# Two PSUM banks for the first attention's scores, and a bank of its own for the maxima rows

**Profile.** One profiled execution on the slowest core, in us unless ns is written; L12 is line 12 of the kernel. 1 busy time (PEld: TensorE's weight loads), 2 busy tenths in 40 slices (PEclk: granted clock), 3 DMA queues, 4 the chain that ended last, 5 costly groups with the idle time before them and its releaser, 6 DMA issues.

```text
span 987.7 us, 22438 instructions
## 1 busy us (share of the span) xinstructions
PE 875.0 (89%) x8350; PEld 538.7 (55%) x8457; DVE 717.2 (73%) x1955; ACT 513.9 (52%) x1201; POOL 383.7 (39%) x729
## 2 busy tenths in 40 slices
PE   5887878987579888998999999999999999899996
PEld 2444545443234444335555666766666676577654
DVE  3776766676567877657999888888888888733566
ACT  3566657666224343436666665555555555432542
POOL 3543445444334554442333333332333332300185
PEclk8998989999779999999999999999999999999999
DMA  7323322320000000002676766555555666600011
GB/s 261 101 82 81 67 54 66 89 29 7 2 1 1 1 1 1 1 1 41 121 120 117 112 99 103 96 104 97 95 99 103 98 104 95 119 3 1 1 44 43
DMA packets 210428, 65.64 MB, mean 66 GB/s; under 512 B 203008, under 2 KB 206608, under 8 KB 210192
## 3 DMA queue, kind: packets, MB, share of 16 engines
q1 hardware_dynamic: 210320, 64.19, 33.3%
HBM read 17.92 MB, written 4.19 MB: 22 GB/s over the span
## 4 chain that ended last, share of the span: by engine, by line
PE 53%; DVE 21%; issue 7%; POOL 6%; DMA 6%; ACT 6%; SPq 1%; POOLq 0%; DVEq 0%; ACTq 0%
PE bank L417 12%; PE bank L418 11%; PE bank L416 10%; DMA att<-w_lo 5%; PE bank L760 3%; PE bank L762 3%; PE bank L761 3%; DVE nm L1230 3%; PE bank L543 3%; DVE w_lo L1254 2%; ACT scr L895 2%; DVE scr L1172 2%; ACT att L941 2%; POOL scr L1714 2%; PE bank L464 2%
## 5 line engine op out<-in xcount | busy, mean ns | idle before, releaser
L985 ACT ACTIVATE att<-att,nm 128x512 f32<-128x512 f32 (+3 forms) x256 | 141.5, 553 | 104.1 <-DVE nm L1243 102.7
L416 PE MATMUL bank<-w_hi,scr 128*128 128x256 bf16 (+1 forms) x566 | 169.4, 299 | 6.1 <-DVE scr L1172 3.1
L417 PE MATMUL bank<-w_lo,scr 128*128 128x256 bf16 (+1 forms) x575 | 173.1, 301 | 1.9 <-issue 1.8
L418 PE MATMUL bank<-w_hi,scr 128*128 128x256 bf16 (+1 forms) x572 | 171.9, 301 | 0.1
L895 ACT ACTIVATE scr<-bank 128x256 bf16<-128x256 f32 (+3 forms) x208 | 110.2, 550 | 112.1 <-PE bank L762 43.0
L1230 DVE TENSOR_REDUCE nm<-bank 128x1 f32<-128x512 f32 (+3 forms) x256 | 110.3, 483 | 44.0 <-PE bank L488 44.0
L1243 DVE CUSTOM_DVE_ANT_0 att<-bank,consts 128x512 f32<-128x512 f32 (+3 forms) x256 | 113.4, 483 | 15.0 <-PE bank L418 15.0
L941 ACT ACTIVATE att<-bank 128x512 f32<-128x512 f32 (+1 forms) x192 | 90.9, 528 | 61.3 <-PE bank L527 60.6
L1749 POOL TENSOR_SCALAR wqkv_hi<-att,rr 128x512 bf16<-128x512 f32 (+3 forms) x128 | 66.0, 535 | 140.2 <-DVE rr L1260 140.2
L1172 DVE TENSOR_TENSOR scr<-bank,scr 128x256 bf16<-128x256 f32 (+1 forms) x144 | 75.1, 535 | 48.2 <-ACT scr L895 48.2
L1749 POOL TENSOR_SCALAR w_hi<-att,rr 128x512 bf16<-128x512 f32 (+3 forms) x128 | 66.0, 535 | 104.6 <-DVE rr L1260 104.6
(11 more groups left out here) (177 smaller groups left out, 2107.4 us busy)
## 6 DMA issues: line engine op xcount, KB each, us to landing
scr<-wall_in SPq DMA_DIRECT2D x19, 512.0 KB, 4.7
x_tok<-x_tok_in SPq DMA_DIRECT2D x1, 2048.0 KB, 10.2
v_by_token<-scr SPq DMA_DIRECT2D x16, 128.0 KB, 1.8
scr<-v_by_token SPq DMA_DIRECT2D x16, 128.0 KB, 3.2
scr<-x_t_in SPq DMA_DIRECT2D x3, 512.0 KB, 6.0
out<-x_tok SPq DMA_DIRECT2D x3, 512.0 KB, 2.7
scr<-wqkv_in SPq DMA_DIRECT2D x2, 384.0 KB, 3.4
att<-w_hi SPq DMA_TRANSPOSE x32, 3.3
```

Source lines behind the costliest of these rows:

```text
L416: pe.matmul(out, l_hi, r_hi, start=start, stop=False, skip_group_check=check)
L417: pe.matmul(out, l_hi, r_lo, start=False, stop=False, skip_group_check=check)
L418: return pe.matmul(out, l_lo, r_hi, start=False, stop=stop, skip_group_check=check)
L985: last = act.activation(at, at, ACT.Exp, bias=nm[:, j % 2, qt:qt + 1], scale=-1.0, accum_out=rs[:, j % 2, qt:qt + 1])
```

**Timings so far.**

| what | before |
|---|---|
| median of 3 runs | 989.48 us (987.34 to 991.6) |
| profiled execution, its time and its span | 989.61 us, 987.7 us |
| TensorE, VectorE, ScalarE, GpSimd busy, whole span | 89%, 73%, 52%, 39% |
| 40 to 235 us (slots of the first attention) waits: `ACT att L941 <- PE bank L527` | 54.0 us in 34 |
| same stretch: `DVE nm L1230 <- PE bank L488` | 40.6 us in 45 |
| 140 to 190 us: PE, DVE, ACT, POOL busy | 42.99, 35.85, 29.87, 22.04 us |
| 190 to 235 us: PE, DVE, ACT, POOL busy | 38.70, 32.70, 31.53, 21.64 us |

**Computes.**

```python
Q = (x @ Wq.T).reshape(b, h, t, d)
K = (x @ Wk.T).reshape(b, h, t, d)
V = (x @ Wv.T).reshape(b, h, t, d)
scores = jnp.einsum('bhqd,bhkd->bhqk', Q, K)
scores = jnp.where(causal, -jnp.inf, scores)
weights = jax.nn.softmax(scores / jnp.sqrt(jnp.float32(d)), axis=-1)
ctx = jnp.einsum('bhqk,bhkd->bhqd', weights, V)
```

**Change tried.** The scores use banks 0 and 1 by turns, so that head h of a chunk always goes to bank h and waits for the reduction of the same head in the chunk before. The maxima rows go to bank 2. They wait for the copy of the maxima rows before, and no longer for the stack and values that shared their bank; the stack no longer waits for the copy of the maxima rows. The next stage, which uses bank 2 too, waits for the last of these copies.

```diff
             def l0_stack(g, which):
                 tok = (q_tok, k_tok)[which][g % 2]
-                hold(pe, a["qt"], 2 * g - 2 + which)
...
-                out = [bank[(6 * p + 2 * chunk + h) % 3] for h in range(2)]
+                out = [bank[h] for h in range(2)]
...
-                                hold(pe, a["max"], 6 * p + 2 * chunk + h - 2)
+                                hold(pe, a["max"], 6 * p + 2 * chunk + h - 1)
...
             def l0_row_maxima(p):
                 g, j = divmod(p, 2)
-                if j == 1:
-                    pe.wait_ge(a["vt"], min(g + 3, NT))
-                    pe.wait_ge(a["stk"], min(g + 2, NT))
-                else:
-                    pe.wait_ge(a["stq"], min(g + 2, NT))
+                hold(pe, a["qt"], p)
                 pe.wait_ge(a["spl"], p + 1)
-                pe.matmul(bank[7][:, :], ident_b[:, :], q_stack[g % 2][:, ds(j * TOK, TOK)], ...
+                pe.matmul(bank[2][:, :], ident_b[:, :], q_stack[g % 2][:, ds(j * TOK, TOK)], ...
                 for qt in range(TT):
-                    last = pe.matmul(bank[7][:, qt * P:(qt + 1) * P], m_cols[p % 2][:, qt, :], ident_b[:, :],
+                    last = pe.matmul(bank[2][:, qt * P:(qt + 1) * P], m_cols[p % 2][:, qt, :], ident_b[:, :],
...
                             pe.wait_ge(a["max"], 6 * NP)
+                            pe.wait_ge(a["qt"], NP)
...
-                copy(q_max[p % 2], bank[7][:, :]).then_inc(a["qt"], 1)
+                copy(q_max[p % 2], bank[2][:, :]).then_inc(a["qt"], 1)
...
-                        last = dve.tensor_reduce(nm0[:, p % 2, h, qt:qt + 1], bank[n % 3][:, col:col + w], AX.X,
+                        last = dve.tensor_reduce(nm0[:, p % 2, h, qt:qt + 1], bank[n % 2][:, col:col + w], AX.X,
```

More of the change, by code:

```diff
@@ L496, in l0_row_maxima @@
                 g, j = divmod(p, 2)
-                if j == 1:
-                    pe.wait_ge(a["vt"], min(g + 3, NT))
-                    pe.wait_ge(a["stk"], min(g + 2, NT))
-                else:
-                    pe.wait_ge(a["stq"], min(g + 2, NT))
+                hold(pe, a["qt"], p)
                 pe.wait_ge(a["spl"], p + 1)
-                pe.matmul(bank[7][:, :], ident_b[:, :], q_stack[g % 2][:, ds(j * TOK, TOK)], start=True, stop=False,
+                pe.matmul(bank[2][:, :], ident_b[:, :], q_stack[g % 2][:, ds(j * TOK, TOK)], start=True, stop=False,
                           skip_group_check=True)
                 for qt in range(TT):
-                    last = pe.matmul(bank[7][:, qt * P:(qt + 1) * P], m_cols[p % 2][:, qt, :], ident_b[:, :],
+                    last = pe.matmul(bank[2][:, qt * P:(qt + 1) * P], m_cols[p % 2][:, qt, :], ident_b[:, :],
                                      start=False, stop=True, skip_group_check=True)
```

**Effect.** The edit hardly moved the run time (-0.2%).

| | before | after |
|---|---|---|
| median of 20 runs each | 989.86 us (987.34 to 992.84) | 987.72 us (986.17 to 989.86) |
| ratio | | 0.998, 95% interval 0.9971 to 0.9989 |
| profiled execution, its span | 987.7 us | 985.0 us |
| TensorE, VectorE, ScalarE, GpSimd busy | 89%, 73%, 52%, 39% | 90%, 73%, 52%, 39% |
| 16 KB instruction fetches (queue q8) | 68 | 67 |

The change is worth 2.1 us, 0.2%. A second set of 10 runs of after gave 0.9991 (0.9979 to 1.0004), an interval that takes in no gain at all, so the size of the gain is known to a microsecond or so at best.

The account below looks back on a forecast made before the run. No engine is full; a chain between TensorE, ScalarE and VectorE bounds the first attention. Even slots gain some 2 us, odd slots 0, the fill loses about 1: 1 to 2 us gained of 989.5, so 988.5 us, range 982 to 996.

Parts of the forecast that it names:

- Even slots: First attention, even slots: 0.23 us given back at the stack, about 0.1 us delay; some 2 us gained over 16 groups.
- Odd slots: First attention, odd slots: VectorE took up chunk 1's scores at 198.10 anyway, earlier stack gives almost nothing; counted 0.
- The rival: First attention, odd slots: late scores pass 0.65 us each to the values, 10 us, so 999 us; slower by over 0.5%: 0.22.
- The fill of the pipeline: Filling of the first attention's pipeline, with little else between the chunks: may lose about 1 us.
- The sum of these: Whole kernel: 1 to 2 us gained of 989.5, below what can be told from the spread of the runs.

**Why the time came out as it did.**

**The main cause of the measured 2.1 us is not in the banks.** The change leaves TensorE's program 29 instructions shorter. That moves the moments at which its 16 KB blocks of instructions are fetched by DMA, and in the second attention, whose code is the same in both kernels and whose transposes begin some 200 us after the changed code ends, the fetches no longer fall into four of the 128 DMA transposes, numbers 17, 49, 81 and 113, for which TensorE stands waiting. A transpose that is hit takes about 4 us to its last packet in place of 2.89. The stretch with the transposes took 400.5 and 401.0 us before, 398.1 and 397.7 after, 2.9 us less. The proof is in the kernel before with 29 of its idle waits left out and nothing else: this stretch took 397.7 us, and the kernel was 0.33% faster (0.22 to 0.44%) without any change of banks. The other way round, the changed kernel with 29 idle waits put in was not faster than before (ratio 1.0009, 0.9997 to 1.0021), and its stretch took 399.7 us.

The Trainium skill, Runtime: NRT & Kernel Launch, Instruction fetch mechanics, says that instructions come in blocks of 16 KiB, 256 instructions, over a DMA queue of the sequencer's own, and that crossing a block's boundary is mostly hidden. The trace agrees on the blocks. TensorE ran 8,457 products and as many weight loads in after, and with 431 instructions that only wait that makes 17,345 / 256 = 67.8 blocks, where the trace of after has 67 packets of 16 KB. In before it is 17,374 / 256 = 67.9, with 68 packets. What shows in the time here is the toll of the fetches on other transfers, by the 4 us in place of 2.89.

The prediction, step by step (a group of 128 tokens takes an even and an odd slot of the pipeline; in the lockstep of two banks a head's scores are written only after the same head's maximum of the chunk before is done):

- **Even slots: TensorE's wait at the stack, 0.23 us, comes back, the lockstep takes 0.1 us; some 2 us over all groups.** Right where the clock is at its upper level. In the slot compared, the second reductions came 1.90 us after the first in place of 1.83, and the stack 2.23 us after them in place of 2.41. Most of the groups with nothing else to gain take 12.92 us in place of 13.07 to 13.10 (one took 0.2 us more, which is open).
- **Odd slots: nothing either way.** Half right. The lockstep cost nothing there, as forecast: TensorE stood 0.37 us at the second head's mask, and VectorE's next reductions came 1.89 us after the first in place of 1.86. But the earlier stack was counted as worth nothing in the slot whose copy of the key stack stood 0.23 us for this very stack. That wait is gone, and the copy comes 3.22 us after the first reductions in place of 3.51. It is so in four of the thirteen groups behind the third key stack, which are 0.46 to 0.58 us shorter in place of 0.15 to 0.18.
- **The rival, that each odd slot passes 0.65 us down VectorE's chain.** Did not occur at the upper level of the clock (1.89 us against 1.86). Where part of a group lay at the lower level something of the kind did: the two groups with a granted clock of 0.57 over 8 us took 0.4 us more each. The prediction had no term for the clock. Gains and losses together make 1.7 us from the third key stack to 240 us (196.60 to 194.91).
- **The fill of the pipeline may lose about 1 us.** The term that was mis-sized. It lost 2.05 us between the first and the third key stack at like clocks (27.30 to 29.35 us). With the fill alone put back on three banks it took 26.97 us, and the context copy at 240 us came 2.6 us sooner. In the fill little else lies between the chunks, and VectorE's idle time ahead of the two later chunks of one pair grew by 1.0 us; I priced a place where each waits for the other by the same measure as one where other work covers the wait.
- **The sum of these, 1 to 2 us gained.** It came true as a number (2.1 us) and not as a mechanism: that was luck. The bank change by itself gives 0 at the end of its code in the first trace of each kernel (240.01 against 239.97 us), and with both programs at the longer length it costs 0.9 us, with an interval of -0.3 to +2.1. At the shorter length the changed kernel stands at 0.998 and 0.9991 of before and the old banks with 29 waits left out at 0.9967, in separate sets of runs: 1.3 to 2.4 us slower, so no gain there either. The step that I missed is the length of TensorE's instruction stream: I took the code behind 260 us, being unchanged, as worth nothing.

The parts by themselves: two score banks with the maxima rows left where they were cost 4.4 us (0.44%, 0.28 to 0.60%); the same two banks with the maxima rows in a bank of their own, at the same program length, cost 0.9 us. So the bank for the maxima rows is worth about 3.5 us by the medians. By one trace of each, at the same clock in the fill, it is 2.7 us at 240 us (243.19 to 240.46). The two score banks take all of it; whether they take more is within the noise.

**What to carry to other kernels.**

When a change of a microsecond or two gives a gain, look for where in the span it arises before crediting the change: mark the same landmarks in both traces, and if the distance opens in code that is the same in both, look there for what moved. A fixed program has its instruction fetches at nearly fixed places, so adding or dropping idle instructions can move them on or off a transfer that is waited for; a candidate within 0.3% of the old kernel is best compared at the same number of instructions. The length does not settle all of it: in the changed kernel brought back to before's length three of the four transposes were slow again, and why the first was spared is open. Compare traces at like clocks, stretch by stretch: one execution differs from the next of the same kernel by more than such a change is worth. And a bank taken from a rotation cost most where the pipeline fills (2.05 us of 27), with little other work between writer and reader, and where the clock is low.

**What the runs showed of the hardware.**

- One 16 KB instruction fetch that falls on a running DMA transpose can put about a microsecond on it (last packet 3.9 to 4.4 us after issue in place of 2.89), and most of the 16 DMA engines stand idle meanwhile. On numbers 17, 49, 81 and 113, each fetch at 1.2 to 2.4 us after the issue did so, and those at 2.77 to 2.95 us did nothing. But the moment alone does not decide: at 2.75 us it did harm in the second trace of before and at 2.74 none in the second of after, and in after number 109 took 4.04 us with a fetch at 3.07.
- The granted clock in the fill differed from execution to execution of one kernel (0.81 and 0.70 from 14 to 45 us in two traces of after), and the fill with it (29.35 and 31.84 us), while from the third key stack to 240 us they took nearly the same (194.91 and 195.50 us).
- Executions of one program repeat the place of a fetch to some tenths of a microsecond: at transpose 81 it came 2.05 us after issue in the first trace of before and 1.43 in the second, at number 17 2.40 and 2.75 us, and all four hits were there both times.
